# Moving two shared down products behind the last routed round, together with a reordered start and gate computation

### Which function is being tuned?

```python
def _L0_ffn_ref(x, router_w, w_gate, w_up, w_down, ws_gate, ws_up, ws_down, sg_w, sg_b):
    probs = softmax(x @ router_w)
    gates, idx = top_k(probs, 2)
    gates = gates / sum(gates)
    g = silu(einsum('bsd,edh->bseh', x, w_gate))
    u = einsum('bsd,edh->bseh', x, w_up)
    expert_out = einsum('bseh,ehd->bsed', g * u, w_down)
    routed = einsum('bse,bsed->bsd', dense_g, expert_out)
    shared = silu(x @ ws_gate) * (x @ ws_up) @ ws_down
    alpha = sigmoid(x @ sg_w + sg_b)
    return alpha * shared + (1.0 - alpha) * routed
# tower: h = layernorm(conv(onehot(ids)))
#        h = h + attention(layernorm(h))      elu+1 features, causal, out @ Wo * sigmoid(x @ Wg)
#        h = h + ffn(layernorm(h))
```

### Which lines change?

`FILL` are dummy products on TensorE. At the start the casts of the attention weights and the first normalised tiles change order, and the constants of GpSimd are set first. In the last attention group GpSimd subtracts its three weight chunks behind the masks instead of between them. `low3(2)` goes ahead of `normed3_last(1)`. The gate of the two choices is computed with a tanh of half the logit difference instead of exp and reciprocal, and the places of the first choice come ahead of two shared hidden steps. The down products of tiles 0 and 2 of group 2, which stood ahead of the first round, stand behind the last round's down products, with their additions. Nothing of the computation is left out.

```diff
--- before.py
+++ after.py
@@ -28,7 +28,7 @@
 SHARED = 768
-FILL = (2, 6)
+FILL = (2, 2, 1)
 SECOND = (4, 5)
@@ -162,7 +162,7 @@
         diff = sb("diff", [P, TILES])
-        ratio = sb("ratio", [P, TILES])
+        lean = sb("lean", [P, TILES])
         pick = sb("pick", [P, 2, TILES, EXPERTS], F32R)
@@ -499,26 +499,21 @@
                     rsqrt(0, g + 2)
-                for n in range(4):
+                for n in range(8):
                     affine(g, n)
                 if not more:
-                    low_chunk(g, 0)
-                for n in range(4, 8):
-                    affine(g, n)
-                if not more:
-                    low_chunk(g, 1)
                     rsqrt(2, g - 1)
-                    low_chunk(g, 2)
+                    for j in range(LANES):
+                        low_chunk(g, j)
+            pool.memset(vp[:, :, :, HD:HD + 1], 1.0).then_inc(s_const, 1)
+            pool.memset(fresh[:, :, 1:], 1.0).then_inc(s_const, 1)
+            pool.memset(fresh[:, :, 0:1], 0.0).then_inc(s_const, 1)
+            pool.memset(empty[:, :, :], 0.0).then_inc(s_empty, 1)
             pool.wait_ge(s_const, 2)
...
             rsqrt_first(0, 1)
-            pool.memset(vp[:, :, :, HD:HD + 1], 1.0).then_inc(s_const, 1)
-            pool.memset(fresh[:, :, 1:], 1.0).then_inc(s_const, 1)
-            pool.memset(fresh[:, :, 0:1], 0.0).then_inc(s_const, 1)
-            pool.memset(empty[:, :, :], 0.0).then_inc(s_empty, 1)
             rsqrt_first(1, 0)
@@ -571,11 +566,11 @@
-            def embed(g):
+            def embed(g, tiles=range(GT)):
                 if g:
-                    act.wait_ge(s_h0, GT * g)
-                for t in range(GT):
+                    act.wait_ge(s_h0, GT * (g - 1) + tiles[-1] + 1)
+                for t in tiles:
                     if t % 2 == 0:
@@ -669,13 +664,14 @@
             embed(0)
-            embed(1)
...
             act.activation(wqk[:, 0::2, :], raw_qk[:, :, :], ACT.Copy).then_inc(s_whi, 1)
-            high_first(0)
+            embed(1, (0, 1))
             act.wait_ge(s_aw[1], 16)
             act.activation(wvg[:, 0::2, :], raw_vg[:, :, :], ACT.Copy).then_inc(s_whi, 1)
+            high_first(0)
+            embed(1, (2, 3))
             high_first(1)
@@ -711,16 +707,22 @@
             logits(GROUPS - 1, 1)
-            shared(0, 0, 3)
-            act.wait_ge(s_diff, 1)
-            act.activation(ratio[:, :], diff[:, :], ACT.Exp).then_inc(s_exp, 1)
+            shared(0, 0, 1)
+            act.wait_ge(s_lgv, GROUPS)
             act.activation(one[:, :, 0], lg[:, :, EXPERTS], ACT.Tanh, bias=half_gb[:, 0:1],
                            scale=0.5).then_inc(s_exp, 1)
-            act.wait_ge(s_exp, 2)
-            act.activation(tmp2[:, :, 1], ratio[:, :], ACT.Copy, bias=1.0).then_inc(s_exp, 1)
+            act.wait_ge(s_exp, 1)
             act.activation(alpha[:, 1, :], one[:, :, 0], ACT.Copy, scale=-0.5, bias=0.5).then_inc(s_exp, 1)
             act.activation(alpha[:, 0, :], one[:, :, 0], ACT.Copy, scale=0.5, bias=0.5).then_inc(s_exp, 1)
-            shared(0, 3, HTILES)
+            shared(0, 1, 2)
+            act.wait_ge(s_diff, 1)
+            act.activation(lean[:, :], diff[:, :], ACT.Tanh, scale=0.5).then_inc(s_exp, 1)
+            act.wait_ge(s_exp, 4)
+            act.activation(gates[:, 0, :], lean[:, :], ACT.Copy, scale=-0.5, bias=0.5).then_inc(s_exp, 1)
+            act.activation(gates[:, 1, :], lean[:, :], ACT.Copy, scale=0.5, bias=0.5).then_inc(s_exp, 1)
+            shared(0, 2, HTILES)
@@ -1009,22 +1011,20 @@
                     divide(g - 1, 1)
-                if g + 2 < GROUPS:
+                if 0 < g < GROUPS - 2:
                     next_onehot(g + 2)
...
                     feature(g, m)
-                    if g == 0:
-                        if m == 0:
-                            scaled_by_gamma(1)
-                        elif m == 1:
-                            embedding_norm(1)
-                        else:
-                            gathered(1, 1, h_of(1), s_h0, (2 * m - 4, 2 * m - 3))
+                    if g == 0 and m == 0:
+                        next_onehot(2)
+                    if g == 0 and m in (1, 2):
+                        scaled_by_gamma(1, (2 * m - 2, 2 * m - 1))
                 if g == 0:
-                    variance(1, 1, 1e-5)
+                    embedding_norm(1)
+                    statistics(1, 1, h_of(1), 1e-5, s_h0)
                 if g >= 2:
@@ -1071,14 +1071,14 @@
             scaled_by_gamma(0, second)
+            normed(0, first)
             embedding_norm(0, second)
-            normed(0, first)
             gathered(1, 0, h_of(0), s_h0, second)
             variance_first(1, 1, 1e-5)
+            low_first(0)
+            normed(0, second)
             dve.wait_ge(s_whi, 1)
             weights_low(0)
-            low_first(0)
-            normed(0, second)
             weights_low(1)
@@ -1095,9 +1095,9 @@
             normed3_last(0)
+            low3(2)
             normed3_last(1)
             logits(0)
-            low3(2)
             dve.memset(ends[:, :, :], 0.0).then_inc(s_clear, 1)
@@ -1147,7 +1147,6 @@
             total = run[:, :, TILES - 1]
-            shared_hidden(0, 2)
@@ -1162,19 +1161,20 @@
                                           scalar=float(P), in1=tmp[:, :, :], op0=ALU.mult, op1=ALU.add))
-            shared_hidden(0, 3)
-            dve.wait_ge(s_exp, 4)
-            step(dve.reciprocal(tmp2[:, :, 2], tmp2[:, :, 1]))
-            dve.tensor_tensor(x3[:, :, 1], tmp2[:, :, 2], alpha[:, 1, :], ALU.mult).then_inc(s_gate, 1)
-            dve.wait_ge(s_gate, 1)
-            aside(dve.tensor_tensor(gates[:, 1, :], ratio[:, :], x3[:, :, 1], ALU.mult))
-            for k in range(2):
+            dve.wait_ge(s_exp, 5)
+            dve.tensor_tensor(x3[:, :, 1], gates[:, 0, :], alpha[:, 1, :], ALU.mult).then_inc(s_gate, 1)
+            def places(k):
                 step(dve.tensor_tensor(tmp2[:, :, :], tmp[:, :, :], pick[:, k, :, :].bitcast(F32), ALU.mult))
...
+            places(0)
+            shared_hidden(0, 2)
+            shared_hidden(0, 3)
+            places(1)
+            dve.wait_ge(s_exp, 6)
+            step(dve.tensor_tensor(gates[:, 1, :], gates[:, 1, :], alpha[:, 1, :], ALU.mult))
             shared_hidden(0, 4)
@@ -1265,7 +1265,7 @@
                 else:
-                    add_shared(2, (3,), 7)
+                    add_shared(2, (3,), 6)
@@ -1276,7 +1276,7 @@
             low_rows(0, 0)
-            add_shared(2, (0, 1, 2), 6)
+            add_shared(2, (1,), 5)
             for i in range(ROUNDS):
@@ -1288,9 +1288,10 @@
             for m in range(HTILES):
-                shared_hidden(3, m)
                 if m == 0:
                     results(ROUNDS - 1, 0)
+                    add_shared(2, (0, 2), 7)
+                shared_hidden(3, m)
                 if m >= HTILES - 3:
@@ -1408,7 +1409,10 @@
                                   start=k == 0, stop=k == 4)
-                    if k == 3:
+                    if k == 0:
+                        for _ in range(FILL[2]):
+                            pe.matmul(bank[5][:, 0:D], zero[:, 0:P], zero[:, 0:D], start=True, stop=True)
+                    if k == 2:
                         transposes_first(1)
@@ -1508,13 +1512,15 @@
-            def shared_up(g, m, halves=(0, 1)):
+            def shared_up(g, m, halves=(0, 1), between=None):
...
                     for n, (x, w) in enumerate(pieces(x3t, wgu, slice(c, c + P), bass.ds(g * GN, GN))):
+                        if between and k and n == 3:
+                            between()
                         mm = pe.matmul((shared_bank, up_bank)[k](g, m)[:, :], w, x, start=n == 0, stop=n == 4)
@@ -1523,7 +1529,7 @@
                 if 0 in tiles:
-                    wait(pe, s_shr, GT * g)
+                    wait(pe, s_shr, GT * g + 2 * (g == 2))
                 together = len(tiles) > 1
@@ -1628,8 +1634,7 @@
             counts(0)
-            shared_up(0, 2)
-            counts(1)
+            shared_up(0, 2, between=lambda: counts(1))
             shared_up(0, 3)
@@ -1644,7 +1649,6 @@
                 shared_up(2, m)
-            shared_down(2, (0, 2))
             pe.wait_ge(s_eid, 1)
@@ -1699,7 +1703,8 @@
                 if i == 0:
-                    pe.wait_ge(s_shr, 2 * GT + 3)
+                    pe.wait_ge(s_shr, 2 * GT + 1)
                     shared_down(2, (3,))
@@ -1709,11 +1714,14 @@
-            pe.wait_ge(s_shr, 3 * GT)
+            pe.wait_ge(s_shr, 2 * GT + 2)
             for i in range(1, ROUNDS):
...
             down(ROUNDS - 1, False, experts[ROUNDS - 1])
+            pe.wait_ge(s_ys, SLOTS - 2)
+            shared_down(2, (0, 2))
...
                 shared_up(3, m)
```

More of the change, by code:

```diff
@@ L501, in attention @@
                     rsqrt(0, g + 2)
-                for n in range(4):
+                for n in range(8):
                     affine(g, n)
                 if not more:
```

(14 more changed lines are left out.)

### What did one profiled run look like?

One profiled execution on the slowest core, in us unless ns is written; L12 is line 12 of the kernel. 1 busy time (PEld: TensorE's weight loads), 2 busy tenths in 40 slices (PEclk: granted clock), 3 DMA queues, 4 the chain that ended last, 5 costly groups with the idle time before them and its releaser, 6 DMA issues.

```text
span 278.5 us, 5252 instructions
## 1 busy us (share of the span) xinstructions
PE 260.9 (94%) x1601; PEld 235.9 (85%) x1601; DVE 191.5 (69%) x561; ACT 149.4 (54%) x386; POOL 125.5 (45%) x142
## 2 busy tenths in 40 slices
PE   1797999999999999898999999989999999999994
PEld 1785888898898889576898998989999999998893
DVE  2979998587448699776327523257899899885295
ACT  4157959829738745427403102145887888874210
POOL 0641675346336581100577777300465555566200
PEclk9999999999999999999999999999999999999999
DMA  4508996006005006100124122241343443311496
GB/s 118 209 0 259 269 231 173 0 4 171 0 2 161 8 4 215 40 2 0 43 86 130 57 74 86 74 98 45 105 125 104 120 124 112 89 68 63 136 336 248
DMA packets 22876, 29.15 MB, mean 105 GB/s; under 512 B 5010, under 2 KB 17579, under 8 KB 22852
## 3 DMA queue, kind: packets, MB, share of 16 engines
q1 hardware_dynamic: 19190, 21.76, 28.1%
q0 software_dynamic: 3408, 7.02, 7.3%
q10 hardware_dynamic: 254, 0.08, 0.1%
HBM read 16.38 MB, written 12.46 MB: 104 GB/s over the span
## 4 chain that ended last, share of the span: by engine, by line
PE 62%; DVE 13%; DMA 6%; issue 6%; POOL 5%; ACT 4%; SPq 1%; POOLq 1%; ACTq 0%; DVEq 0%
PE bank L1668 12%; PE bank L1518 7%; PE bank L1441 5%; PE bank L1434 5%; PE bank L1367 4%; PE bank L1535 4%; POOL sorted_x L548 4%; PE bank L1351 4%; PE bank L1451 3%; DMA wgu<-routed 3%; PE bank L1690 3%; PE bank L1688 2%; PE bank L1365 2%; PE bank L1660 2%; PE bank L1675 2%
## 5 line engine op out<-in xcount | busy, mean ns | idle before, releaser
L557 POOL DMA_INDIRECT routed<-ys,dest x39 | 37.9, 972 | 45.2 <-DVE ys L1254 37.3
L1518 PE MATMUL bank<-x3t,wgu 128*128 128x512 f32 x240 | 57.4, 394 | 0.8 <-DVE hid L983 0.8
L1518 PEld LDWEIGHTS bank<-x3t,wgu 128*128 128x128 f32 x240 | 44.5, 188 | 10.3 <-DVE hid L983 1.2
L548 POOL DMA_INDIRECT sorted_x<-x,pos x32 | 32.8, 1024 | 30.0 <-DVE pos L1176 19.8
L701 ACT ACTIVATE sg<-bank 128x512 f32<-128x512 f32 x24 | 14.3, 597 | 50.4 <-PE bank L1518 50.3
L983 DVE TENSOR_TENSOR hid<-bank,sg 128x512 f32<-128x512 f32 x24 | 16.6, 690 | 31.5 <-ACT sg L701 22.3
L1535 PE MATMUL bank<-wsdn,hid 128*128 128x192 f32 x192 | 32.4, 326 | 0.1
L1535 PEld LDWEIGHTS bank<-wsdn,hid 128*128 128x128 f32 x192 | 31.4, 190 | 0.9 <-issue 0.6
L486 POOL TENSOR_TENSOR wgu<-stage,wgu 128x768 fp32r<-128x768 f32 x12 | 22.0, 1858 | 9.8 <-DVE xt L888 9.5
L1668 PE MATMUL bank<-wgu,xst_even 128*128 x105 | 21.6, 348 | 0.1
L1367 PE MATMUL bank<-vp,sT 128*128 128x65 f32 x128 | 19.5, 275 | 0.0
(11 more groups left out here) (202 smaller groups left out, 566.7 us busy)
## 6 DMA issues: line engine op xcount, KB each, us to landing
stage<-w_gu_dram SPq DMA_DIRECT2D x12, 384.0 KB, 3.8
sorted_x<-empty SPq DMA_DIRECT2D x6, 582.0 KB, 11.4
wgu<-routed SPq DMA_DIRECT2D x8, 384.0 KB, 6.4
xs<-sorted_x SPq DMA_DIRECT2D x26, 97.0 KB, 2.0
stage<-w_dn_dram SPq DMA_DIRECT2D x4, 384.0 KB, 4.5
out_dram<-h SPq DMA_DIRECT2D x3, 384.0 KB, 4.6
xs<-sorted_x SPq DMA_DIRECT2D x13, 65.0 KB
routed<-ys,dest POOLq DMA_INDIRECT x39, 2.3
```

The costliest lines, as they stand in the source:

```text
L548: pool.indirect_dma_start(out=sorted_x, out_offset=bass.IndirectOffsetOnAxis(ap=pos[:, k, t:t + 1].bitcast(U32), axis=0), in_=x3[:, t, :], ...
L557: pool.indirect_dma_start(out=routed, out_offset=bass.IndirectOffsetOnAxis(ap=dest[:, odd, KEPT[j]:KEPT[j] + 1].bitcast(U32), axis=0), in_ ...
L1518: mm = pe.matmul((shared_bank, up_bank)[k](g, m)[:, :], w, x, start=n == 0, stop=n == 4)
```

### How long did it take before?

| what | value |
|---|---|
| time, median of 3 runs | 279.6 us (279.55 to 279.92) |
| the profiled execution's own time | 280.28 us |
| its span | 278.5 us, 5252 instructions |
| TensorE matmul (PE) busy | 260.9 us (94%) |
| TensorE weight load (PEld) busy | 235.9 us (85%) |
| VectorE (DVE) busy | 191.5 us (69%) |
| ScalarE (ACT) busy | 149.4 us (54%) |
| GpSimd (POOL) busy | 125.5 us (45%) |
| granted TensorE clock | 0.998 of full speed |

### What was expected?

The prediction took the kernel as bound by TensorE nearly throughout (260.9 of 278.5 us busy). Its terms summed as 279.6 - 2.3 + 3.5 = 280.8 us, with a range of 279.1 to 282.3 us.

### Faster or slower?

The edit cost 2.0% of the run time.

The kernel after takes 285.47 us (median of 4 runs, 283.59 to 286.02) against 279.58 us (median of 4 runs, 279.50 to 279.92) before: ratio 1.0196, 95% interval 1.0147 to 1.0246. The prediction was 280.8 us with a range of 279.1 to 282.3 us.

A forecast was written before the change was run, and what follows sets the result against it.

The forecast's parts named there:

- a gain of 2.3 us: Ahead of the sorted rows TensorE gains 2.3 us: 0.8 hidden-step wait, 0.9 last attention group, 0.6 first products.
- a tail of 3.5 us: At the kernel's end the moved products push TensorE out by 4.4 us, fewer additions follow, so it ends 3.5 us later.
- the freed time becomes waiting: Ahead of the first round, the 4.06 us of down products taken away become waiting unless the sorted rows come sooner.
- the rows come sooner only by TensorE's own gain: Second-choice scatters already wait 1.08 us for a row update tied to TensorE's pace; rows gain only TensorE's earlier 2.3 us.
- The gate computation: In group 1's shared expert, the shorter gate computation removes TensorE's wait for the hidden step, gaining 0.8 us.
- The end of attention: Around the last attention group, 0.9 us gained: tiny addition no longer 1.31 us beside GpSimd's subtraction, third group's low parts sooner.
- The start: In the first products about 1 us gained, partly given back as ScalarE waits for the later embedding norm; 0.6 us counted.

### Why was the prediction wrong?

The prediction said slower, 280.8 us, and the kernel takes 285.47 us. **The main cause is the move of the two down products.** With the move undone and all else kept, the kernel takes 279.57 us against 279.98 us before (ratio 0.9996, interval 0.9961 to 1.0031); with the move alone it takes 285.65 us (ratio 1.0194). The move costs twice: its 4 us of products at the end lengthen the chain there by 3.6 us, and the waiting that they leave ahead of the first round lets TensorE's clock fall.

The forecast change of 1.2 us was a gain of 2.3 us and a tail of 3.5 us. Two steps failed. The clock behind the longer wait had no term in the sum and cost 1.35 us here, and 1.1 to 1.9 us in the other runs with that wait. The gain ahead of the rows did not come: in the profiled execution it was a loss of 0.8 us, so 3.1 of the 4.5 us that the forecast was short there; over ten executions with the move undone, the other changes came to something between 1.1 us gained and 0.9 us lost.

- **That the freed time becomes waiting: right.** 4.06 us of products were taken away where TensorE had already waited 0.64 us for the sorted rows; the wait became 4.54 us.
- **That the rows come sooner only by TensorE's own gain: right.** As TensorE lost time instead, they came 0.8 us later. The first scatter did start 4.1 us sooner, counted from the first full shared up step, as forecast. But the second choice's scatters wait for a row update that stands behind the fifth hidden step of the second group. GpSimd's wait there grew from 1.08 to 4.10 us. With the update behind the third step, TensorE's wait fell to 2.10 us and the time to 281.56 us, which is still not below the 279.98 us of the kernel before.
- **The step that was missing: the clock.** The sum had no term for what the wait does to the products behind it. After 4.54 us without products the granted clock stood at 0.50, the lower of its two levels (1.2 GHz, against 2.4), for 3.4 us; 12 instructions of a down product took 3.25 us instead of 2.12. With 13 dummy products in the wait the clock stayed at 1.00 and the stage from the rows' first transpose to group 3's first up step fell from 70.89 to 69.57 us, which is what the kernel before needs (69.54). So this is 1.3 us; with the move alone it was 1.9 us, as the clock was low for 6.8 us, the last 2.2 us of the wait included. A wait of 2.10 us cost nothing of this kind. The Trainium skill, "TensorE: Matmul & The Clock Gate", section "HAM oscillation — how this bites in real kernels", says that TensorE is throttled again when it waits too long between bursts of products; by that rule, the trace agrees (0.50 behind the 4.54 us).
- **The tail, put at 3.5 us: right in size, wrong in detail.** From group 3's first up step to the last additions it is 26.67 us instead of 23.07, so 3.6 us more. TensorE's end moved by 4.2 us, against 4.4 forecast; of the 0.3 us of waiting for a free bank in it the trace shows at most 0.1. The forecast was then that TensorE's end decides and a single addition of 0.35 us follows it. Instead four additions run in a row again (1.39 us) and end 0.8 us behind TensorE (1.3 before), since VectorE begins its six additions of routed rows, 5.88 us, only behind the last hidden step of group 3, which the move made late. The 0.6 us between 4.2 and 3.6 is about what VectorE waited for a load between those additions before (0.48 us).
- **The gain ahead of the rows, put at 2.3 us: wrong, it was a loss of 0.8 us.** Its three terms:
  - The gate computation, put at 0.8 us: from the first full shared up step to the first down products it is 12.13 us instead of 13.46, so 1.3 us gained. The wait of 0.79 us for the hidden step is gone, and so are two table loads of ScalarE of 1.28 us each, as tanh followed silu without one. The Trainium skill, "ScalarE: Activation LUTs", section "Table sets: the hidden batching unit", says that calls are to be grouped by the set that holds them; the trace agrees: exp between silu calls brought a load of 1.28 us each way, tanh none.
  - The end of attention, put at 0.9 us gained: it lost 1.3 us (29.34 us against 28.04). I read that a small addition of VectorE was stretched to 1.31 us beside a subtraction of GpSimd, and counted that as saved. It was saved, but the three subtractions in one block of 5.37 us now ran beside four normalisations, which took 3.90 us instead of 1.29, and TensorE waited 1.7 us for the next weighed tile. The first two normalisations ended only as GpSimd's subtractions ended, 1.4 and 1.9 us after their starts instead of 0.4 us, while the three subtractions took 1.8 us each, as alone. With the subtractions apart again the stretch is 27.44 us. The Trainium skill, "SBUF — State Buffer", section "Who interferes with whom", says that a tensor_scalar in a two-port mode and a GpSimd instruction block each other for a whole instruction. No row shows the mode of the normalisations; if it is such a one, the trace agrees in that they alone were stretched, two of them to the end of a subtraction, and took 1.29 us for the four where a subtraction ran beside only their first 0.3 us.
  - The start, put at 0.6 us gained: the last group's first scores came 0.9 us later in the profiled execution (93.71 against 92.79), but 1.1 us sooner (91.67) in that of the kernel with the move undone, whose code is the same up to there. The first four products of the projections took 1.22 us in the one and 0.74 us in the other. Five profiled kernels have this start and the same number of dummies: where the four took 1.22 us, the scores came at 93.71 and 93.45 us, and where they took 0.74 us, at 91.67, 91.61 and 91.54 us. So the pace of the start is worth 2 us, more than the 0.6 us forecast, and it can fall either way. The times of the kernels with this start spread by 2 to 5 us (283.59 to 286.02, 278.61 to 281.98, 280.24 to 284.76), those of the kernel before by 0.4 us in its own four runs and by 2.5 us in the 19 taken beside the runs with the move undone or alone (279.72 to 282.26, all but two below 280.8). What puts the start at one pace or the other stays open: four more dummy products kept the four at 0.74 us but delayed the first transposes by 1.8 us, and the start was as late. Nor is the pace one of the changed start alone: the 12 dummy instructions of the kernel before took 3.88 us in its profiled execution and 2.62 us in that with the move alone, whose code is the same there.

Stage by stage, the profiled execution after against before adds up: +0.9 at the start, +1.3 at the end of attention, -1.3 in the gate computation, -0.1 up to the rows, +1.35 from the rows to group 3 and +3.6 to the last additions, together +5.7 us, of 5.8 us of span. The +0.9 at the start belongs to the slower of its two paces and not to the change as such. The range was too narrow as well: it allowed 1.5 us upwards, with three untested terms of gain and none for a pace that changes.

### What carries over to other kernels?

Work that fills a wait is only worth moving if the wait goes, or if the place it moves to has slack: look for what releases the wait, and move that first. Here the row update held the rows back, and the end of the kernel had no slack on either chain. When TensorE's wait grows by some microseconds, price the slower products behind it too, and when a job of GpSimd moves, check what VectorE does beside its new place. What the earlier row update is worth with the two products left ahead of the first round was not run.

### What did the runs show of the hardware that was not expected?

- Around a wait of 4.54 to 4.67 us TensorE's granted clock fell to 0.50, for 3.4 us in one kernel and 6.8 us in another, and the next stage of some 70 us took 1.1 to 1.9 us longer (70.63, 70.89, 71.26 and 71.47 us); behind waits of 0.64, 0.78 and 2.10 us, and where 13 dummy products left a wait of 0.28 us, it took 69.54 to 69.58 us each time.
- A normalisation of 128x192 on VectorE takes 0.37 us alone (four in a row 1.24 us). Beside GpSimd's subtractions of 128x768 (1.8 us each) two took 1.4 and 1.87 us, each until a subtraction ended. The tiny addition that took 1.31 us before did the same: it ended at 102.23 us, and the subtraction beside it at 102.20 us.
- In the start of the kernel after, four products of 256 columns took 1.22 us in one execution and 0.74 us in that of another kernel with the same code there, while the profile says a granted clock of 1.00 for this window in both:

```profile
15.00:17.00 2.00, 1.73 (x7) 1.73 (x8) 1.94 (x6) 0.22 (x1) 0.52 (x1) 1.00 0.00 0
```

(the kernel after), against this with the move undone, where more than twice as many products (x19 against x7) fall in the same time:

```profile
15.00:17.00 2.00, 2.00 (x19) 2.00 (x18) 1.97 (x5) 0.00 (x0) 0.41 (x1) 1.00 0.00 0
```

So in short stretches the length of known products tells more of TensorE's pace than the granted clock in the profile.
